# Two GpSimd weight blocks moved, first scores waiting by query halves, key maxima turned one product later

### What is the reference?

```python
# layer 0: a modulated mix over the sequence, three projections, tanh, residual
x = x + tanh(mix(x, cond) @ w @ a1 @ a2 + bias)
# layer 1: attention over the tokens (plus a rank-one term of the condition)
Q2, K2, V = x @ Wq2 + bq2, x @ Wk2 + bk2, concat(cond, x) @ Wv + bv
A = softmax(Q2 @ K2.T / sqrt(256)) - alpha * softmax(A1)
y = A @ V
# a gated FFN with activations and weights rounded to 8-bit levels, 704 inner features
xq = fake_quant(y)                       # one scale from the largest |y|
h = silu(xq @ q(w_gate).T) * (xq @ q(w_up).T)
out = x + fake_quant(h) @ q(w_down).T    # q: one scale a row, from its largest |w|
```

### What was edited?

GpSimd's block m = 4 (the first half of the down weight) goes from behind pair 6 to behind pair 5, and m = 5 from behind pair 6 to behind pair 7, with a wait there until VectorE has made its three low halves. The first widening of the rounded outputs on GpSimd takes the two channels of piece 2 in the other order. The scores of pair 0 wait for the low half of query channel 0 ahead of their first product, and for that of channel 1 ahead of the fourth, where they waited for both. For the last pair the key maxima are turned ahead of product 16 of the first tile instead of 15.

```diff
@@ gpsimd
             for g in range(NP):
                 prob_lo(g)
-                for m in {2: [0], 3: [1], 4: [2], 5: [3], 6: [4, 5]}.get(g, []):
+                if g == NP - 1:
+                    pool.wait_ge(ptl_ready["dve"], low_halves(g, 3, "dve"))
+                for m in {2: [0], 3: [1], 4: [2], 5: [3, 4], NP - 1: [5]}.get(g, []):
                     k, part = m // 2, m % 2
                     n = (IC if k < 2 else DC) // 2
                     ffn_weight(k, range(part * n, (part + 1) * n), n)
...
+            x_widen(2, 1, xi_dve, 4)
             x_widen(2, 0, xi_act, 2)
-            x_widen(2, 1, xi_dve, 4)
             x_widen(3, 0, xi_dve, 5)
@@ tensor, scores(g, between)
-                pe.wait_ge(ql_ready, DC * (g // 2 + 1))
+                if g >= 1:
+                    pe.wait_ge(ql_ready, DC * (g // 2 + 1))
                 pe.wait_ge(x1l_ready, DC * 2 * (b + 1))
+
+                def query_half(n):
+                    if n % 3 == 0:
+                        pe.wait_ge(ql_ready, n // 3 + 1)
+
...
                     last = three_passes(ps[:, k // 2, k % 2 * QP:(k % 2 + 1) * QP],
                                         [(x1h[:, b, c, t], x1l[:, b, c, t], queries(xh, g, c), queries(xl, g, c))
-                                         for c in range(DC)])
+                                         for c in range(DC)], query_half if g == 0 and k == 0 else None)
...
-                attend(g - 1, {(0, 15): lambda: key_max_T(g), (1, 3): lambda: spread_top(g)})
+                attend(g - 1, {(0, 15 if g < NP - 1 else 16): lambda: key_max_T(g), (1, 3): lambda: spread_top(g)})
```

### What did one profiled run look like?

The page is one execution under the profiler, slowest core; times in us unless marked ns, Lnnn a source line. Parts: engine busy times, 40 slices in busy tenths (PEclk is TensorE's granted clock), DMA queues, the critical chain, the costliest instruction groups (busy, mean ns, idle before and its releaser), DMA issues.

```text
span 210.6 us, 3671 instructions
## 1 busy us (share of the span) xinstructions
PE 200.6 (95%) x1398; PEld 168.4 (80%) x1402; DVE 163.1 (77%) x335; ACT 112.8 (54%) x180; POOL 95.4 (45%) x103
## 2 busy tenths in 40 slices
PE   7989999999999999999999999999999899989694
PEld 2778898889999999999999999999999554434232
DVE  3386788996689478697696886958679699988995
ACT  5288655661347536173181541905418699973970
POOL 3017314430003518059288294693962009673570
PEclk9999999999999999999999999999999999999999
DMA  5999402910000000000101001000000000000028
GB/s 147 356 396 372 178 2 78 324 39 0 3 0 0 3 0 0 3 2 5 33 3 25 9 2 37 3 12 19 3 0 0 2 3 0 2 0 3 0 85 314
DMA packets 12305, 12.96 MB, mean 62 GB/s; under 512 B 3968, under 2 KB 9600, under 8 KB 12288
## 3 DMA queue, kind: packets, MB, share of 16 engines
q1 hardware_dynamic: 12144, 12.72, 18.1%
q10 hardware_dynamic: 144, 0.01, 0.1%
HBM read 9.91 MB, written 2.10 MB: 57 GB/s over the span
## 4 chain that ended last, share of the span: by engine, by line
PE 70%; DVE 18%; ACT 4%; DMA 3%; issue 2%; SPq 1%; POOL 1%; DVEq 0%; ACTq 0%
PE ps L1141 49%; PE ps L1457 9%; DMA xn<-in_x 3%; PE ps L1310 3%; DVE hi L1018 2%; PE ps L1522 2%; PE ps L1125 2%; PE ps L1362 2%; DVE hmax L975 2%; DVE hq L1022 1%; DVE downT L821 1%; DVE ctl L647 1%; ACT xh L451 1%; PE ps L1275 1%; PE ps L1281 1%
## 5 line engine op out<-in xcount | busy, mean ns | idle before, releaser
L542 ACT ACTIVATE prob<-prob 128x512 f32<-128x512 f32 x32 | 19.8, 620 | 35.4 <-DVE prob L844 35.4
L1141 PE MATMUL ps<-xh,x1h 128*128 128x256 f32 x128 | 37.0, 289 | 0.1
L1089 POOL TENSOR_TENSOR ptl<-prob,pth 128x512 fp32r<-128x512 f32 x16 | 20.3, 1296 | 35.4 <-ACT pth L451 35.4
L1141 PE MATMUL ps<-xh,x1l 128*128 128x256 f32 x128 | 36.1, 282 | 0.0
L1141 PE MATMUL ps<-xl,x1h 128*128 128x256 f32 x128 | 36.1, 282 | 0.0
L1141 PE MATMUL ps<-vh,ptl 128*128 128x258 f32 x112 | 31.6, 282 | 0.0
L821 DVE TENSOR_REDUCE downT<-ps 128x256 f32<-128x1024 f32 x16 | 19.4, 1214 | 10.4 <-PE ps L1141 10.4
L1141 PEld LDWEIGHTS ps<-xh,x1h 128*128 128x128 f32 x128 | 24.4, 190 | 0.6 <-DVE xl L802 0.6
L1141 PEld LDWEIGHTS ps<-xl,x1h 128*128 128x128 f32 x128 | 24.4, 191 | 0.0
L1141 PEld LDWEIGHTS ps<-xh,x1l 128*128 128x128 f32 x128 | 24.4, 191 | 0.0
L1089 POOL TENSOR_TENSOR ptl<-prob,xh 128x512 fp32r<-128x512 f32 x13 | 16.5, 1300 | 17.2 <-ACT xh L451 17.2
(11 more groups left out here) (226 smaller groups left out, 554.9 us busy)
## 6 DMA issues: line engine op xcount, KB each, us to landing
xTs<-in_x_turned SPq DMA_DIRECT2D x4, 512.0 KB, 9.1
result<-x1T SPq DMA_DIRECT2D x7, 256.0 KB, 2.1
xn<-in_x SPq DMA_DIRECT2D x4, 256.0 KB, 5.9
xn<-in_x SPq DMA_DIRECT2D x2, 512.0 KB, 7.7
wdn<-in_L_ffn_w_down SPq DMA_DIRECT2D x1, 704.0 KB, 6.3
wgn<-in_L_ffn_w_gate SPq DMA_DIRECT2D x1, 640.0 KB, 4.5
wun<-in_L_ffn_w_up SPq DMA_DIRECT2D x1, 640.0 KB, 5.4
a<-in_L_ffn_aux_weight SPq DMA_DIRECT2D x2, 256.0 KB, 6.1
```

Source lines behind the costliest of these rows:

```text
L542: act.activation(prob[:, 2 * k:2 * k + 2, :], prob[:, 2 * k:2 * k + 2, :], ACT.Exp, scale=ATT_SCALE).then_inc(p_ready, 1)
L1089: pool.tensor_tensor(ptl[:, g % 2, 2 * k:2 * k + 2, :], prob[:, 2 * k:2 * k + 2, :], pth[g % 2][:, 2 * k:2 * k + 2, :].bitcast(F32), ALU.s ...
L1141: last = pe.matmul(dst, a, b, start=(n == 0), stop=(n == len(passes) - 1))
```

### What were the times without the change?

| | |
|---|---|
| measured time, median of 3 | 211.78 us (211.73 to 211.93) |
| profiled execution | 212.41 us |
| its span | 210.6 us |
| PE busy | 200.6 us (95%) |
| DVE busy | 163.1 us (77%) |
| ACT busy | 112.8 us (54%) |
| POOL busy | 95.4 us (45%) |
| granted TensorE clock | 9 tenths or more in all 40 slices |
| chain that ended last | PE 70%, DVE 18%, ACT 4%, DMA 3% |

### Faster or slower?

Run time stayed within half a per cent, down by 0.2%.

The kernel after takes 211.45 us (median of 20 runs, 211.19 to 211.94), the kernel before beside it 211.95 us (20 runs, 211.42 to 212.35). The ratio is 0.998, with a 95% interval of 0.9972 to 0.9988: 0.25 to 0.59 us faster, 0.42 in the middle (the two medians by themselves lie 0.50 apart). Ratios here are taken from fast runs; one run of twelve of the repeated kernel, at 1106.9 us, is left out of them. The profiled execution has a span of 209.6 us against 210.6. Most of that 1.0 us is no gain of the change: the rank column starts at 47.87 instead of 48.55, and 0.68 us of the difference stands there already, with the first loads of x (in the chain 5.58 us against 6.28). So I compare stretches that begin behind it.

What follows compares the result with a forecast made beforehand. TensorE, busy nearly without a gap, was taken to set the time through both attention stages. From 211.78 us, 0 (first scores) - 0.37 (last softmax) + 0.05 (late block) = -0.32 gave 211.46 us, range 211.10 to 211.80.

Steps and rivals of the forecast that it cites:

- First scores by query halves: Pair 0's scores start up to 0.29 us earlier, but the rank column still waits for VectorE: 0 us.
- Last softmax: Last pair's maxima and sum, freed of GpSimd's down rows, with one product moved: spread starts 0.37 us earlier.
- the eleven products: TensorE products ahead of the last pair's second spread, eleven instead of twelve, counted at 1.53 us.
- The small sum: VectorE's small addition in the last softmax took 0.60 us before, against 0.23 in pair 6.
- First block one pair forward: Needs 2.55 us, falls in GpSimd's idle 3.10 us after 142.78, so off the path.
- Late block over the last outputs: Block behind the last softmax, about 162.6 to 165.2, runs over VectorE's critical last outputs: charged 0.05 us.
- The strongest way to a slower kernel: Late block holds VectorE in the last outputs, two stalls of 0.37 us: 212.15 us; chance of slower 0.08.

Runs made afterwards that it cites:

- the repeated kernel: The kernel after, unchanged, run once more beside the kernel before: 211.55 us against 211.94, ratio 0.9982.
- the product on alone: Kernel before with only the last pair's key maxima turned ahead of product 16 instead of 15: 211.93 us against 212.02, ratio 0.9996.

### Why was the prediction right?

The main cause is a hold of VectorE by GpSimd. Two rows of the down weight were rounded on GpSimd while VectorE computed the last pair's query maxima. Two VectorE instructions on the chain that TensorE waits for stayed busy until GpSimd's instruction beside them was done: the sum of two columns (L834) took 0.60 us and the maximum of the key halves (L825) 0.55; with the blocks moved alone they took 0.16 and 0.42, and that kernel ran at 0.9987 of before (0.9978 to 0.9996). With the key maxima of the last pair also turned one product later, the stretch from the last key maximum to the last pair's first product fell from 6.71 us to 6.35 or 6.36.

- **First scores by query halves: 0 us forecast, 0 measured.** The argument was that the rank column waits for a VectorE vector that comes no earlier. The scores did start about 0.3 us earlier, and TensorE then stood 0.34 us ahead of the rank column. VectorE had no idle time there, as the argument said, but it counted as work what looks in part like the same hold: an addition of four columns on that chain took 0.40 us and ended 0.02 us behind a GpSimd instruction, where the same form took 0.16 with GpSimd idle. What the split wait is worth without that hold was not tried. With this part alone the ratio was 1.0008 (0.9998 to 1.0018); with all but this part the kernel ran at 0.9985, with all of it, beside that, at 0.9982.
- **Last softmax: 0.37 us forecast, 0.35 to 0.36 measured.** The blocks alone bring 0.25 us of it (6.46 us); turning the maxima one product later alone brings nothing (6.73 us, ratio 0.9996); together they bring more than the sum. While the held instructions set the spread of the query maxima, TensorE's order of work could not matter. Once they were free, the twelve products ahead of the spread set it, and there one product fewer is worth 0.10 us.
- **The 0.37 us came out by luck in part.** The forecast gave the eleven products 1.53 us from the transposes of the key maxima to the spread of the query maxima; three traces with the whole change or all but the split wait show 1.59 to 1.61, and in the pair before twelve products had taken 1.71. So the spread came 0.30 to 0.32 us earlier, not 0.37. The rest came behind it, where the forecast saw no change: from the spread to the last pair's first product it takes 3.01 or 3.02 us instead of 3.06. The spread itself takes 0.38 us in the four kernels in which TensorE's products set it, and 0.43 in the three in which TensorE waits for VectorE ahead of it; why was not tried further.
- **Another duration was wrong, without effect.** The small sum was put at 0.23 us, after the pair before; it took 0.16. In the pair before it was itself held for a moment: it ended at 142.30 with a GpSimd instruction that ended at 142.28. The spread waited for TensorE's products by then, so the 0.07 us did not count.
- **First block one pair forward: off the path, as said.** It ran from 142.15 to 144.72 and left GpSimd 0.58 us idle ahead of the next low halves.
- **Late block over the last outputs: 0.05 us forecast, none found.** The first tile's reciprocal, output and maximum took 0.17, 0.48 and 0.42 us with the block beside them, as with GpSimd idle, and the stretch to the rounding 8.98 to 9.00 us against 9.00. The block was over when the second tile's output ran. The strongest way to a slower kernel, two stalls of 0.37 us there, did not come: the reciprocal and the output read PSUM, and the maximum is a reduction of one tensor.
- **The size.** The forecast was 0.32 us less, and the ratio gives 0.42 (0.25 to 0.59). From the last key maximum to the final additions three traces without the moved blocks took 50.52 us; two of the kernel after took 50.14 and 50.15, and one of it without the split wait 50.14: 0.37 or 0.38 less. Counted from the rank column, 103 us further ahead, those three traces gain 0.29, 0.38 and 0.40. The term that was mis-sized in the end is the 0.05 us for the late outputs. That 211.46 us lay beside the measured 211.45 was helped by chance: it was taken from a time before of 211.78 us, and that kernel's median over 20 runs is 211.95.

The Trainium skill, page "SBUF — State Buffer", section "Who interferes with whom", says that a VectorE instruction with two inputs in SBUF contends with a GpSimd instruction that reads SBUF, and that one with at most one SBUF input outside the two-port modes does not. The traces agree: both instructions with two SBUF inputs, the sum and the maximum, were held (0.60 and 0.55 us), and the output (L865) with one input from PSUM kept its 0.48 us beside the block.

What stays open: whether the late place of the second block shows in the time. With it back behind pair 6 the stretch from the last key maximum to the last pair's first product was 0.13 us longer, but the measured ratio was 0.9975 (0.9966 to 0.9984), no worse than that of the kernel after. Its own wait and the order of the widenings were not tried alone; from the rounding of x to the final additions, where the widenings lie, the kernel before took 34.81 us and the kernel after 34.80.

### What carries over to other kernels?

A tiny VectorE addition on a serial chain can take nearly four times its own time (0.60 us instead of 0.16) when a long GpSimd instruction runs beside it: look for small operations whose duration differs from one round of a loop to the next, and see whether they end together with a GpSimd instruction. A hold shows as busy time of VectorE, not as idle time. Move the GpSimd work under VectorE operations that read PSUM or under reductions (a single tensor is not enough, see below), and only then shift TensorE's order of work around the chain, since that shift is worth nothing as long as the hold sets the end. A wait relaxed in front of an engine is worth only what the next wait of that engine does not take back.

### What did the runs show of the hardware?

The held operations end at nearly the same distance from the end of the GpSimd instruction each time. The sum of two columns ended 0.01 us behind it in the kernel before (155.35 and 155.34) and with the split wait alone (154.97 and 154.96), and together with it with the product on alone (154.61 both). The maximum over 256 columns ended 0.27 us behind it in the kernel before (153.76 and 153.49), and 0.26 us behind it with the second block back behind pair 6 (153.15 and 152.89), and 0.28 us with the product on alone (153.03 and 152.75). The hold seems to go the other way too: the GpSimd instruction that began at 153.46, while that maximum ran, took 1.01 us, where the same one took 0.85 without such an instruction beside it; it took 1.01 us in all three traces in which it began there.

An instruction that reads a single tensor can be held as well. The kernel before, ahead of the attention:

```profile
38.44 2.54 POOL L1060 TENSOR_TENSOR x1l<-x1T,x1h 128x512 fp32r<-128x512 f32 x2 [4.42 <-ACT x1h L451]
...
39.79 1.22 DVE L778 TENSOR_SCALAR small<-small 128x2 f32<-128x2 f32 x1
...
41.91 0.17 DVE L784 TENSOR_SCALAR small<-small 128x2 f32<-128x2 f32 x1
```

The multiplication of two columns (L778) took 1.22 us and ended at 41.01, the second of GpSimd's two subtractions at 40.98. The same form (L784) took 0.17 us with GpSimd idle. The kernel after shows the same, 1.23 us. So a longer hold than the two that the change removed is left in both kernels; what it costs in the time was not tried.

One program's stretch of 103.4 us between two fixed points differed by 0.10 us between two executions (103.49 and 103.39), as much as one of the parts of the change is worth; the stretch from the last key maximum to the last pair's first product agreed within 0.01 us.
